# Decoder layer with a routed FFN on one core: each block's down weights come with its gate and up weights

**Profiler page.** The page is one execution under the profiler, slowest core; times in us unless marked ns, Lnnn a source line. Parts: engine busy times, 40 slices in busy tenths (PEclk is TensorE's granted clock), DMA queues, the critical chain, the costliest instruction groups (busy, mean ns, idle before and its releaser), DMA issues.

```text
span 510.8 us, 9520 instructions
## 1 busy us (share of the span) xinstructions
PE 411.5 (81%) x2683; PEld 281.9 (55%) x2706; DVE 353.0 (69%) x1076; ACT 249.6 (49%) x664; POOL 294.6 (58%) x319
## 2 busy tenths in 40 slices
PE   6848878789669579999979897999868869898760
PEld 5725444354344345567857565767757657774450
DVE  1743797757977877877938778878735766758830
ACT  2555555655635556656336555574433426533221
POOL 7240672654598774642679688825772776128631
PEclk9998989979979989999989998999998988999975
DMA  8980101001022003123533433444644745411110
GB/s 198 287 227 2 42 0 43 1 1 42 1 94 88 7 21 114 54 83 131 168 118 103 145 100 106 151 134 164 227 166 155 237 155 175 152 42 41 37 41 21
DMA packets 61362, 52.02 MB, mean 102 GB/s; under 512 B 6640, under 2 KB 49152, under 8 KB 61312
## 3 DMA queue, kind: packets, MB, share of 16 engines
q1 hardware_dynamic: 57728, 44.08, 27.2%
q0 software_dynamic: 3584, 7.35, 4.9%
HBM read 16.34 MB, written 14.88 MB: 61 GB/s over the span
## 4 chain that ended last, share of the span: by engine, by line
PE 38%; DVE 21%; POOL 18%; issue 13%; ACT 4%; DMA 3%; POOLq 0%; DVEq 0%; ACTq 0%
POOL xs_d L750 8%; PE psG L1023 6%; POOL hrstd L717 3%; PE psB L941 3%; PE psM L1067 3%; POOL y_rows L767 3%; PE psM L977 3%; PE psT L1039 2%; PE psM L923 2%; DVE cmat L1364 2%; PE psB L1055 2%; PE psB L950 2%; PE psA L1055 2%; DVE res L1396 1%; ACT decay L1148 1%
## 5 line engine op out<-in xcount | busy, mean ns | idle before, releaser
L1023 PE MATMUL psG<-xsT,expert_w 128*128 128x128 f32 x616 | 89.8, 292 | 16.5 <-DVE hidden_rows L1621 10.6
L1023 PEld LDWEIGHTS psG<-xsT,expert_w 128*128 128x128 f32 x616 | 79.6, 201 | 31.7 <-DVE hidden_rows L1621 14.5
L717 POOL TENSOR_TENSOR hrstd<-hvar,minushalf 128x16 f32<-128x16 f32 x16 | 46.7, 2916 | 26.4 <-DVE hvar L1384 26.3
L1206 ACT ACTIVATE hidden_rows<-psG 128x256 f32<-128x256 f32 x77 | 29.5, 385 | 59.4 <-PE psG L1023 58.6
L1039 PE MATMUL psT<-dwT,hidden_rows 128*128 x308 | 50.7, 289 | 4.2 <-DVE hidden_rows L1621 2.1
L1148 ACT ACTIVATE decay<-psM 128x512 f32<-128x512 f32 x64 | 38.4, 600 | 28.6 <-PE psM L923 27.0
L1039 PEld LDWEIGHTS psT<-dwT,hidden_rows 128*128 128x128 f32 x308 | 43.0, 198 | 15.2 <-issue 14.4
L1364 DVE SCALAR_TENSOR_TENSOR cmat<-psB,decay 128x512 f32<-128x512 f32 x52 | 34.6, 686 | 22.7 <-PE psB L941 15.1
L708 POOL TENSOR_TENSOR qmask<-x1T,headmask 128x512 f32<-128x512 f32 x32 | 34.8, 1093 | 26.5 <-PE psB L941 18.8
L1616 DVE SCALAR_TENSOR_TENSOR hidden_rows<-hidden_rows,psG 128x256 f32<-128x256 f32 x77 | 31.7, 412 | 20.8 <-ACT hidden_rows L1206 20.6
L923 PE MATMUL psM<-decay_x,decay_w 128*128 128x512 f32 x64 | 40.2, 628 | 7.2 <-issue 2.3
(11 more groups left out here) (272 smaller groups left out, 937.3 us busy)
## 6 DMA issues: line engine op xcount, KB each, us to landing
expert_w<-guw SPq DMA_DIRECT2D x77, 256.0 KB, 2.4
chunk_rows<-xs_d SPq DMA_DIRECT2D x17, 256.0 KB, 3.1
ys_d<-chunk_rows SPq DMA_DIRECT2D x17, 256.0 KB, 2.6
xs_d<-zeros SPq DMA_DIRECT2D x14, 256.0 KB, 3.8
xin<-in_x SPq DMA_DIRECT2D x8, 256.0 KB, 3.3
cin<-in_ctx SPq DMA_DIRECT2D x8, 256.0 KB, 3.4
out<-y_out SPq DMA_DIRECT2D x8, 256.0 KB, 2.6
chunk_rows<-in_L_ffn_W_down SPq DMA_DIRECT2D x1, 1024.0 KB, 7.5
```

What stands on the lines that cost most here:

```text
L717: pool.tensor_tensor(hrstd[:, heads], hvar[:, heads], minushalf[:, 0:2 * H], ALU.pow)\
L1023: ins = pe.matmul(psG[n % 2][:, c0:c0 + S], expert_w[n % AHEAD][:, s, f * 128:(f + 1) * 128], xsT[j % 2][:, i, :], start=True, stop=True)
```

**Old kernel.**

- median of 3 runs: 512.73 us (509.2 to 516.14)
- profiled execution: 512.66 us, its span 510.8 us
- TensorE matmul (PE) busy: 411.5 us, 81%
- TensorE weight load (PEld) busy: 281.9 us, 55%
- VectorE (DVE) busy: 353.0 us, 69%
- ScalarE (ACT) busy: 249.6 us, 49%
- GpSimd (POOL) busy: 294.6 us, 58%
- moved by DMA: 52.02 MB, mean 102 GB/s
- chain that ended last: PE 38%, DVE 21%, POOL 18%, issue 13%, ACT 4%, DMA 3%

**Reference program.**

```python
gate_hidden = jnp.einsum('nh,erh->ner', x, W_A)             # x: 4096 x 128, 8 experts, R = 64
scores = jnp.sqrt(jnp.sum(gate_hidden * gate_hidden, axis=-1))
topk_scores, topk_idx = jax.lax.top_k(scores, 2)
topk_w = jax.nn.softmax(topk_scores, axis=-1)
w_full = jnp.sum(jax.nn.one_hot(topk_idx, 8) * topk_w[..., None], axis=1)
g = jnp.einsum('ner,efr->nef', gate_hidden, W_B)            # F = 256
up = jnp.einsum('nh,efh->nef', x, W_up)
y = jnp.einsum('nef,ehf->neh', jax.nn.silu(g) * up, W_down)
out = jnp.einsum('neh,ne->nh', y, w_full)
```

**Change tried.** The down weights lie in the same SBUF table as the gate and up weights: one row of 768 values an expert instead of 512 (`wts`), of which `guw` and `dwT` are now views. One DMA per block copies all 768 columns to a slot. TensorE takes the down weights from the slot with a fixed address, and reads no expert number any more. A slot may be written again only when the down product of its block is done (`y_ps`) and no longer when its gate and up products are (`gu_ps`). The orders of all five engines are laid out anew; they hold the same steps.

```diff
 ORDER = {
-    "T": "apaaaapppppapappppjppp...
+    "T": "apaaaapppppapappppppjpp...
...
-        guw = sb("guw", [D, E, 2, F])
+        wts = sb("wts", [D, E, 2 * F + FB * D])
+        guw = wts[:, :, 0:2 * F].rearrange("d e (s f) -> d e s f", s=2)
         aw = sb("aw", [D, E * R])
-        dwT = sb("dwT", [128, E, FB, D])
+        dwT = wts[:, :, 2 * F:2 * F + FB * D].rearrange("p e (k d) -> p e k d", k=FB)
...
-        expert_w = [sb(f"expert_w{i}", [D, 2, F]) for i in range(AHEAD)]
+        expert_w = [sb(f"expert_w{i}", [D, 2 * F + FB * D]) for i in range(AHEAD)]
...
                     e = sp.value_load(owner[u % 2][0:1, k:k + 1], min_val=0, max_val=E - 1)
                     if n >= AHEAD:
-                        sp.wait_ge(*gu_ps(n - AHEAD))
-                    sp.dma_start(expert_w[n % AHEAD][:], guw[:, bass.ds(e, 1), :, :].rearrange("d a s f -> d (a s) f"))\
+                        sp.wait_ge(*y_ps(n - AHEAD))
+                    sp.dma_start(expert_w[n % AHEAD][:], wts[:, bass.ds(e, 1), :].rearrange("d a w -> d (a w)"))\
                         .then_inc(expert_loaded[n % AHEAD], 16)
...
-                    if q == 0:
-                        pe.wait_ge(*routed(u, "owner"))
                 elif step[0] == "gu":
                     k = step[1]
                     n, j, i = BLOCK0[u] + k, CHUNK0[u] + k // CH, k % CH
-                    e = pe.value_load(owner[u % 2][0:1, k:k + 1], min_val=0, max_val=E - 1)
-                    owners[n] = e
...
-                                            expert_w[n % AHEAD][:, s, f * 128:(f + 1) * 128],
+                                            expert_w[n % AHEAD][:, s * F + f * 128:s * F + (f + 1) * 128],
...
-                    e = owners.pop(n)
                     pe.wait_ge(*hid_out(n))
...
                         ins = pe.matmul(psT[:, 0:128], hid[n % 2][:, f * S:(f + 1) * S],
-                                        dwT[:, bass.ds(e, 1), f, :].rearrange("f a d -> f (a d)"),
+                                        expert_w[n % AHEAD][:, 2 * F + f * D:2 * F + (f + 1) * D],
                                         start=(f == 0), stop=(f == FB - 1))
...
-                    act.activation(dwT[:, 2 * item[1]:2 * item[1] + 2, :, :].rearrange("f e k h -> f (e k h)"),
-                                   ps[:], ACT.Copy, scale=0.5).then_inc(prep_out, 1)
+                    act.activation(wts[:, 2 * item[1]:2 * item[1] + 2, 2 * F:2 * F + FB * D],
+                                   ps[:].rearrange("f (e w) -> f e w", e=2), ACT.Copy, scale=0.5).then_inc(prep_out, 1)
```

More of the change, by code:

```diff
@@ L31 @@
 ORDER = {
[L32 to L37, removed]
@@ L38 @@
-    "A": "aaaaapappppppppppppajajmauaumaaumuamuuumunmumuuumauauuunjaaajmamuamuumuuhumuhunmuahuumujhuamuaauhunm"
-         "amamuamuujuuuuhunmhumauhmujhuuamuaahuunajmmuamamuhumuuhuumunuhmauhwumujuauuhunaajmamuamuumuahmuhuumu"
[L40 to L49, removed]
@@ L50 @@
-    "S": "lcllllbbbblxxlxbbbbxbbybxbbbybbxbbybbbbybbbbbyxxyxbbbbxbbybbxbbybfxbbfbybbxbbybbxbbybbbybxbbxbbybyxb"
-         "bbbxbbybbxbbybbxbfbyfbbbbybfyyfff",
+    "T": "apaaaapppppapappppppjpppppajqajmaauaumamujaumqaumuuumqmuuumuqauauujuaaqqaajmjmuamamuuhuumuqhumuahuqj"
+         "muuahuumuqaahuaumqamjumamuuauuquujhumqhumauhjmuahuumuqaahuauaqjjrmmumuamahumuuhuuqmuuhqmauhjumuuahqu"
+         "uauajamamumuuamuqhamuhuujmuxhqamujuuhuggqmajhuauumuaqmdgumuudmuxqgauauudugqhdggmdahdgmxahdgmdghdgmdg"
+         "hxuadgdguujrdgdugxqjduguugduajqdgdaxagdagamdgmugamudmuduhqamduhuujmuhqmuhxuuaggujdgdqmxgujhudugudgmd"
+         "mqgdmxgdmuguudugqdhgmduhxuugmudhqgmdghdgmdghxudgdguurdgdgxudgdgqddugxgduudgugdgdxgdgdgdhdegeedexhgge"
+         "dgdgxhdgdgdedegxgdhdgegdedhgxgdeogdgedgdexgdegdegdgodgxedggdegdededoeeeoeeeoeeeoeeeeeoo",
@@ new lines @@
+    "A": "aaaaapappppppppppppajajmauaumaaumuamuuumunmumuuumauauuunjaaajmamamumuuhuumuhumunahumuujhuuamuaauhunm"
+         "amamuamuujuuuuhunmhumauhmujhuuamuaahuunajmmuamamuhumuuhuumunuhmauhwumujuauuhunaajmamuamuumuahmuhuumu"
+         "nxhaumuujuhgmgjahuuumunaamdumuudumgxguuuaudngahdgmdgahdgmxhdgmdghdgmdghxuadgdguudgdugxujudugudngajdw"
+         "gdaxagdgamamudgmudmuguahdmduhuumunhmuhxuuaggudjdgxmugjhuduugndgmdmgdmxgdumuugudgdhgmdufhuxumugdnhfmg"
+         "dghdgmdghxudgdguudgdgxudwgdgddugxgduudgungdgdxgdgdgdhdegedexhggedgdgxhdgdgddegxgdhdgegdedhgxgdwfgdgf"
+         "degdexgdegdgdgfdgxedggdegdeddeeeeeeeeeeefff",
@@ new lines @@
+    "V": "pvappppaiaiavjjjqaqvaqqaqqnaqqnjnvjnaqnajqqaqqahqnhjqnjqhanqhqvanqqnajqahnqhjqnjhqhrnrqanqqnaaqjvqha"
+         "nqqhwjhqnjnhajqwqnavnqqahanqqhjnjqqhhggnqjqvnqqgngagnagqgnhqgahgghagghrggrgqqjgwjgngjgwgagqnqgngqaqa"
+         "hnqaqhhnggjfqjgqghffgngqqfgfngfgnqgqgfffjhfgqqhngghgnghrggrggwwggqqgggnggngnggegeehggegfghfgfgeffgeg"
+         "fhfgfgfehgrgwfwggoegeffgfegffggoegegggeoeeeoefefofeefefoeefeffoffof",
+    "G": "vcccavkkkjkankkvnjknkankkkjvknnankkkjvkwnsnsssassnkkkvjnsnskankkjvknknnakwssssssssjnsnkssksaknvfkfkf"
+         "jfffnkfnfkffnwssssssssnneffffffffffeffwffefefefffefffefefff",
@@ L52 @@
+    "S": "lcllllbbbblxxlxbbxbbybbxbbybbxbbybbbbybbbbybbbyxxxbbxbbybbxbbybbxfbfbybbxbbybbxbbybbbbybbxxbbybbbyxb"
+         "bxbbybbxbbybbxbfbybfbbbybbfbyyfff",
 }
@@ L977, in ab @@
                     pe.matmul(psM[:], x2T[:, i, :], aw[:], start=True, stop=True).then_inc(hid_ps.sem, 1)
-            owners = {}
             def c(u, step):
```

**Predicted.** The prediction took TensorE as the fullest engine where the change acts, but not the only bound. From 512.7 us it took 4 us for reads and register operations and 1 us for the order: about 508 us, range 497 to 518 us.

**After the run.** The edit saved 1.5% of the run time.

The changed kernel took 504.12 us (median of 6 runs, 503.79 to 509.32) against 514.15 us for the kernel before in the same comparison (6 runs, 509.2 to 517.1): a ratio of 0.985, 95% interval 0.9805 to 0.9898. Later beside other kernels it took 504.33 us (10 runs) against 512.89 us (23 runs): 0.987, interval 0.9825 to 0.9917.

What follows compares the result with a forecast made beforehand.

Steps and rivals of the forecast that it cites:

- the likeliest class: Whole kernel: time within 2% of before, chance 0.56, against 0.28 for faster and 0.16 for slower by over 2%.
- The term for the reads: TensorE's queue: removing 154 register operations (7.1 us) and 77 unpriced reads saves 4 us of at most 8.0 us idle time.
- the term for the new order: All engines: the new order can fill a little more of the gaps or open others; given 1 us of gain.
- one claim of safety: Weight DMAs: four slots hold the 10.1 MB more, though each slot is freed a down product later.
- The halving: TensorE's matmul idle time: about half of the at most 8.0 us lies on the chain, so 4 us.
- The forecast DMA share: DMA near 400 us: its share rises from 0.55 to about 0.65 with the larger weight DMAs.
- The weight DMA, forecast at 3.3 us: Each block's weight DMA, 128 KB larger, should take some 3.3 us instead of 2.4.
- The way to slower: SyncE's in-order queue: waiting weight DMAs hold back chunk loads and stores, larger copies slow indirect DMAs; about 523 us.
- What bounds the stretch: 250-300 and 350-400 us: TensorE is fullest, busy 42 to 43 of 50 us, but does not bound everything.

**Why the prediction came near in time, and which of its terms missed.**

The forecast was 508 us, 4.7 us less than the 512.73 us of the time, with a range of 497 to 518 us. Measured were 504.1 us, by the medians 8.6 to 10.0 us and by the ratios 6.6 to 7.7 us less than before in the two comparisons. Direction and range held, and so did the likeliest class, within 2%. The term for the reads was about right, the term for the new order too small, and one claim of safety held in the new order and not in the old.

The main cause is a pair, each about half of the gain. (1) TensorE no longer reads each block's expert number. With the reads and register-addressed down weights put back in the changed kernel the ratio of its time to that of before rose from 0.987 to 0.995, 4.2 us (the medians from 504.3 to 512.6 us). With every read doubled it took 531.8 us. (2) The new order alone, with the old code, took 0.9937 of before, interval 0.9891 to 0.9984, 3.2 us (the medians from 512.9 to 509.5 us). From there to the whole change it is another 3.4 us.

- **The reads and register operations, sized at 4 us.** The forecast said that the rows don't price the 77 reads, bounded the gain by TensorE's idle time, at most 8.0 us, and halved that because about half of it would lie on the chain. Measured by the ratios were 3.4 us (the new order with and without the rest of the change, the larger DMAs included), 4.2 us (reads put back) and 2.2 us (reads taken out in the old order, where the down weights are then always those of one expert). So the size was right, and looking at idle time was the useful step: ahead of the gate and up products TensorE stood idle for nothing that shows 3.7 us before, 4.2 us with the new order alone, 6.2 us with the reads put back, and 0 us in the changed kernel. The halving had no row behind it, and that it came out so near is in part luck. That the reads bring more in the new order than in the old is not shown; the intervals are too wide. The trace of before did price the reads: 306 ns, with 151 + 18 ns behind, 596 ns with the gaps between them. Of that, one read a block was felt with 2.2 to 4.2 us over 77 blocks, 29 to 55 ns each. The doubled read was felt with 19 to 24 us (medians, ratios and the stretch of the blocks give 19.1, 21.4 and 282.1 - 258.6 = 23.5 us), 250 to 305 ns each.
- **The new order, sized at 1 us.** This is the term that was mis-sized. It brought 3.2 us alone in the longer comparison and 5.8 us in a shorter one whose interval reached no change. The mechanism is the end, which the forecast didn't look at. In the profiles the last unit's first down product moved from 445.4 to 424.1 us, the blocks took longer by it (first gate product to last down product from 252.5 to 258.3 us), and the end behind them shrank from 56.7 to 46.0 us. Taking the reads off as well brought the block part to 255.4 us and left the end at 46.0 us.
- **The larger DMAs and later freed slots, said to be held by four slots.** Right for the new order: with 256 KB DMAs and early freeing the kernel took 503.6 us, 0.5 us less, and in the changed kernel TensorE waited 0.4 us for weights. In the old order the claim is not safe: with the reads gone and small DMAs, freeing a slot only after the down product raised the ratio from 0.9957 to 1.0049, 4.7 us, and TensorE waited 7.2 us for weight DMAs. The forecast DMA share of 0.65 near 400 us was measured as 0.64. The weight DMA, forecast at 3.3 us, took 3.0 us (median) in the kernel with the reads put back, which has the same DMA.
- **The way to slower, 523 us.** It named SyncE's queue held up by weight DMAs that wait for down products. It did not happen in the changed kernel. The same code in the old order took 515.5 to 528.2 us in four executions, with 13.6 us of TensorE idle for weight DMAs in the profiled one of 526.0 us. The part of the later freeing in this is shown by the 4.7 us above; the part of the larger DMA was not tried apart and stays open.
- **What bounds the stretch.** That TensorE is the fullest engine and not the only bound held: its busy time in the whole hardly moved (411.5 to 408.7 us), while the span shrank by 9.6 us.

Which letters of the new order shorten the end, and which keep the slots fed, was not separated.

**What to carry to other kernels.**

A register read from SBUF on TensorE costs queue time that no busy column shows, here 0.6 us a block. While products already handed on cover it, little is felt (2 to 4 us over 77 blocks for the first read); once they don't, the next one is felt with a large part of its length (19 to 24 us for the second). Look for idle time called "issue", which grew from 6.2 to 32.8 us when one read became two. A fetch that frees its buffer later should be judged together with the order of the queue that issues it: in the old order the later freeing took back more than the reads had brought (ratio 0.9957 to 1.0049), and in the new one no cost of it showed (503.6 us with early freeing and smaller DMAs, 504.1 us without). When an order is laid out anew, look at the end first: here it moved work of the last unit in between the blocks and shortened what follows them by 10.7 us, of which the longer blocks took back 5.8.

**What the runs showed of the hardware.**

- A read of a number from SBUF to a register on TensorE takes 305 to 315 ns there (median), with 151 + 18 ns behind it, and the second of two in a row takes as long as the first; they start 0.67 us apart. Of these 0.67 us some 250 to 305 ns were felt, the rest was hidden by work already handed on. The page TensorE: Matmul & The Clock Gate of the Trainium skill, under "Architectural detail: the array is 16× 32×32, not 1× 128×128", gives TensorE a queue 64 deep from which weight loads can be pulled ahead of matmuls. With every read doubled, the trace shows products handed on earlier running while a read is under way: in one block four down products until 363.38 us, the read from 362.24 us on. How full the queue was at the reads no run shows.
- The granted clock of the first 50 us was 0.93 in some profiles and 0.80 in others of the same kernel, a mix of the levels of 2.4 and 1.2 GHz, with the same work of TensorE ahead. In the changed kernel the first gate product then started at 199.8 or 207.2 us, and the spans were 501.2 and 507.6 us. A single profile can be off by more than half of the effect studied here.
